# TensorE's order of work in the attention loop: one step at a time, or two steps together

## The edit

TensorE's loop goes over pairs of steps. Its order was scores i, sums i-2, fillers i; it becomes scores i, sums i-3 and i-2, fillers i and i+1, scores i+1, and then scores i+2 of the next pair. The scores of i+1 and i+2 so stand next to each other, as do the two sums and the fillers of two steps. The waits keep their meaning: scores wait for the sigmoid that frees their PSUM tile. The other engines' programs are unchanged.

```diff
-        for i in range(32 * TC + 2):
-            if i >= 2:
-                t.wait_ge(at.sg, i - 1)
-            if i < 32 * TC:
-                scores(i)
-            if i >= 2 and (i - 2) % (2 * TC) == 0 and i < 2 * TC * HP:
-                t.wait_ge(pr.vs, i // (2 * TC) + 1)
-            if i >= 2:
-                key_sums(i - 2)
+        def fill(i):
             b, sc = i // TC, i % TC
-            if sc == 11 and b < 32:
+            if sc == 11:
                 gate_q(b)
             if b <= 16:
                 kq_step(i)
-            if b < 16 or b == 32:
-                continue
+            if b < 16:
+                return
...
+        for i in range(0, 32 * TC + 4, 2):
+            if i >= 2:
+                t.wait_ge(at.sg, min(i - 1, 32 * TC))
+            if i < 32 * TC:
+                scores(i)
+            for e in (i - 3, i - 2):
+                if 0 <= e < 32 * TC:
+                    if e % (2 * TC) == 0 and e < 2 * TC * HP:
+                        t.wait_ge(pr.vs, e // (2 * TC) + 1)
+                    key_sums(e)
+            if i < 32 * TC:
+                fill(i)
+                fill(i + 1)
+                if i >= 2:
+                    t.wait_ge(at.sg, i)
+                scores(i + 1)
```

## The computation

```python
# x: (8, 2048, 1024); attn_a, ffn and attn_b each behind a layer norm
x = x + attn_a(_layernorm(x))            # circular binding
x = x + ffn(_layernorm(x))
x = x + attn_b(_layernorm(x))
x = x + ffn(_layernorm(x))

def attn_b(x, Wq, Wk, Wv, gq, gk, Wo, bo, ln_w, ln_b):   # 16 heads of 64
    x_norm = layernorm(x) * ln_w + ln_b
    q, k = _l2norm(split_heads(x_norm @ Wq)), _l2norm(split_heads(x_norm @ Wk))
    v = split_heads(x @ Wv)
    align = einsum('bhtd,bhsd->bhts', q, k)
    resonance = sigmoid((align - THRESH) * SHARP)
    modulation = resonance * (q @ gq)[..., :, None] * (k @ gk)[..., None, :]
    collapse = einsum('bhts,bhsd->bhtd', modulation, v)
    return merge_heads(collapse) @ Wo + bo
```

## Where the time went without the edit

| | |
|---|---|
| time, median of 3 | 1073.87 us (1071.93 to 1074.4) |
| the profiled execution: time / span of its slowest core | 1072.47 us / 1070.8 us |
| busy share of the span: PE, ACT, DVE, POOL | 87%, 64%, 38%, 32% |
| chain that ended last: PE, ACT, issue, DVE | 61%, 12%, 7%, 6% |
| sigmoids (L1550), 512 in all | 265.2 + 265.3 us busy, mean 1036 ns |
| mean granted TensorE clock, core 2 | 0.971 |

### Profiler output for the unedited kernel

The page is one execution under the profiler, slowest core; times in us unless marked ns, Lnnn a source line. Parts: engine busy times, 40 slices in busy tenths (PEclk is TensorE's granted clock), DMA queues, the critical chain, the costliest instruction groups (busy, mean ns, idle before and its releaser), DMA issues.

```text
span 1070.8 us, 17578 instructions; the slowest of 8 cores (1064.6 to 1070.8 us)
## 1 busy us (share of the span) xinstructions
PE 932.3 (87%) x5622; PEld 361.5 (34%) x5622; DVE 402.7 (38%) x763; ACT 681.8 (64%) x736; POOL 337.7 (32%) x407
## 2 busy tenths in 40 slices
PE   4489959578888878799999999999999999998885
PEld 2254534234444434223232322222233333332222
DVE  5733010255555540333333333332343444433125
ACT  4630012134545445588888888889888888889952
POOL 3334000245456543665446645442000000000000
PEclk9999979879999999899999999999999999999997
DMA  7798038003544430330221044131112121111011
GB/s 216 169 165 42 1 84 182 20 24 107 151 135 118 123 122 14 78 82 22 60 61 41 26 92 103 41 97 45 40 40 80 41 79 40 74 46 40 1 60 79
DMA packets 35405, 81.38 MB, mean 76 GB/s; under 512 B 13555, under 2 KB 14067, under 8 KB 34294
## 3 DMA queue, kind: packets, MB, share of 16 engines
q1 hardware_dynamic: 19142, 68.70, 21.7%
q0 software_dynamic: 16176, 11.57, 8.3%
HBM read 73.72 MB, written 17.57 MB: 85 GB/s over the span
## 4 chain that ended last, share of the span: by engine, by line
PE 61%; ACT 12%; issue 7%; DVE 6%; POOL 5%; DMA 4%; DVEq 4%; SPq 0%; ACTq 0%; POOLq 0%
PE pP L1015 11%; ACT xt L1550 10%; PE pP L879 9%; PE pA L1002 6%; PE pB L1002 5%; PE pP L1039 5%; PE pA L829 3%; PE pP L764 3%; DVEq L1161 2%; PE pB L845 2%; DMA xt<-x 2%; POOL Wb L457 2%; PE pP L624 1%; DVE st L1159 1%; PE pA L813 1%
## 5 line engine op out<-in xcount | busy, mean ns | idle before, releaser
L1550 ACT ACTIVATE xt<-pA 128x1024 bf16<-128x1024 f32 x256 | 265.2, 1036 | 42.8 <-PE pA L1002 40.2
L1550 ACT ACTIVATE xt<-pB 128x1024 bf16<-128x1024 f32 x256 | 265.3, 1036 | 42.5 <-PE pB L1002 40.1
L1015 PE MATMUL pP<-xt,act 128*64 128x512 bf16 x1024 | 208.3, 404 | 0.7 <-ACT xt L1550 0.7
L879 PE MATMUL pP<-fmA,Wb 128*128 128x512 bf16 x384 | 117.3, 387 | 2.3 <-DVE act L1311 2.3
L1002 PE MATMUL pA<-act,act 64*128 64x512 bf16 x512 | 100.4, 386 | 16.4 <-ACT xt L1550 10.2
L1002 PE MATMUL pB<-act,act 64*128 64x512 bf16 x512 | 100.4, 387 | 8.1 <-ACT xt L1550 7.0
L468 POOL TENSOR_TENSOR rr<-rr,mhalf 128x16 f32<-128x16 f32 (+1 forms) x24 | 91.4, 3810 | 21.0 <-DVE rr L1284 20.3
L1015 PEld LDWEIGHTS pP<-xt,act 128*64 128x64 bf16 x1024 | 56.1, 106 | 117.1 <-issue 117.1
L344 POOL TENSOR_SCALAR veps<-mvD 128x1 f32<-128x1 f32 x16 | 3.5, 218 | 291.7 <-DVE mvD L1162 291.7
L492 POOL TENSOR_TENSOR handle<-act 128x512 bf16<-128x512 bf16 x48 | 49.9, 1039 | 141.1 <-DVE act L1311 97.9
L1311 DVE TENSOR_SCALAR act<-pP,qkb 128x512 bf16<-128x512 f32 x48 | 35.9, 748 | 96.7 <-PE pP L879 95.8
(11 more groups left out here) (189 smaller groups left out, 1200.7 us busy)
## 6 DMA issues: line engine op xcount, KB each, us to landing
xt<-x SPq DMA_DIRECT2D x32, 512.0 KB, 6.5
xb<-xt SPq DMA_DIRECT2D x16, 512.0 KB, 7.4
xt<-rn SPq DMA_DIRECT2D x16, 512.0 KB, 6.2
xt<-rn SPq DMA_DIRECT2D x32, 256.0 KB, 3.9
xt<-xb SPq DMA_DIRECT2D x16, 512.0 KB, 3.6
y<-xt SPq DMA_DIRECT2D x16, 512.0 KB, 2.8
act<-bWk SPq DMA_DIRECT2D x8, 512.0 KB, 5.0
act<-bWq SPq DMA_DIRECT2D x8, 512.0 KB, 5.4
```

What stands on the lines that cost most here:

```text
L879: mm = t.matmul(chunk_ps(n), W_[:, 1024 * dc + 128 * hp:1024 * dc + 128 * (hp + 1)], fmA[:, T * dc + 512 * c:T * dc + 512 * (c + 1)], star ...
L1015: mm = t.matmul(pP1[64 * a:64 * a + 64, 512 * (b % 2):512 * (b % 2) + 512], act1[:, 1024 * sc + 128 * hp + 64 * a: 1024 * sc + 128 * hp + ...
L1550: s.activation(RB[:, 1024 * (i % 4):1024 * (i % 4) + 1024], psab(i)[:], AF.Sigmoid, bias=-THRESH * SHARP, scale=SHARP).then_inc(at.sg, 1)
```

## Measured

Run time went up by 1.4%.

The changed kernel takes 1089.5 us against 1074.1 us before: 1.0141 times as long, with a 95% interval of 1.0118 to 1.0164. Both times are medians of four executions, of which one each fell into a slower state of the chip (1168.1 and 1156.2 us); the ratio compares the other three. The page of its profiled execution shows TensorE with less busy time (899.5 us for 932.3) and a longer span.

A forecast was written before the change was run, and what follows sets the result against it. TensorE was taken to set the attention's pace; pairs would free 80 us, only partly cashed because of the tie to ScalarE, leaving some 4% of about 570 us, 24 us. Forecast 1050 us, between 1020 and 1080.

The forecast's parts named there:

- That TensorE set the pace and lost 0.11 us at each change: Attention: TensorE busy 538.59 of 560 us, losing some 0.11 us at each of three split changes per step.
- The 80 us that pairs would free: TensorE's attention loop: three split changes per two steps instead of six free 0.33 us per pair, over 256 pairs.
- The loop through ScalarE: Attention: first scores of a pair to second scores of the next take at least 0.55 + 0.92 + 1.19 = 2.66 us.
- The step that failed is the average: Whole attention, about 570 us: pairs with fewer fillers gain less, so on average some 4% less, 24 us.
- The second term at fault: Attention's second half: fillers following one another more closely may wait for VectorE, a few tenths of a us per block.
- The way to the other side: Attention: 0.11 us paid at every new weight pair, nothing saved, tie to ScalarE costs; 1090 us; slower had chance 0.20.
- the closer tie to ScalarE: Attention: two scores side by side tie TensorE closer to ScalarE, costing about 3% if nothing is saved.

## Afterwards

### Why the prediction was wrong

The forecast was 1050 us, 24 us faster; the kernel became 15 us slower (1089.5 us). The main cause is the wait of the second of two neighbouring scores for ScalarE's sigmoid: 0.54 us between the two on average where 0.22 us would do, 81 us over the attention, where one step at a time lost 26 us to the same wait. With 4 us more in the pairs without fillers this wait grew by 59 us, against 73 us that pairs save. The waits of the fillers (TensorE's other matmuls in the loop) for VectorE, the second cause, rose from 5.3 to 20.0 us by the waits view; by the starts of the matmuls the fillers cost some 26 us more. Read by starts, 73 us saved and 59 and 26 us paid leave the attention some 12 us longer; by the median of the cores it is 9 us.

Three comparisons show that the scores decide. Where the second scores were moved away from the first and all else was left in pairs, the kernel took 1058.2 us, faster than before, with the waits for VectorE no smaller. Where instead the fillers were parted and the scores left side by side, it stayed at 1090.4 us. And with half the sigmoid left out the attention became 26 us shorter one step at a time (558.2 for 584.3 us), but 67 us shorter in pairs (526.6 for 593.5 us), so that pairs won by 32 us what they lose by 9 us with the whole sigmoid.

**That TensorE set the pace and lost 0.11 us at each change between the row-split, the column-split and the whole array: right in the main.** Two scores in a row start 0.22 us apart, four sums take 0.55 us; before, scores took 0.32 us and two sums 0.34 us. The Trainium skill says in "TensorEngine Tiling (Array Packing)", section "Tiling Modes", that a change of the tiling mode drains TensorE; the trace agrees, with some 0.1 us each time. In the 154 steps without fillers, though, TensorE waited for ScalarE already.

**The 80 us that pairs would free: about right.** (0.33 us times 256 pairs is 84.) 26 us for the scores (0.10 us per pair) and 32 us for the sums (0.125 us per pair) were there in every pair. The 0.11 us of the fillers was not: only 355 of 512 steps have fillers, in 214 groups after the change, so 141 changes fell away and not 256, 16 us. That makes 73 us.

**The loop through ScalarE, at least 2.66 us from the first scores of a pair, over two sigmoids, to the second scores of the next: the mechanism was right, and its length too.** Where the second scores waited, 2.63 us passed (median of 165 pairs).

**The step that failed is the average: "Averaged over the attention's about 570 us I expect some 4% less".** The sum was worked out for one kind of pair, which just meets the loop's bound, and carried over to all with a discount. If every pair just met the bound, the mean distance around the loop would be 2.63 us. It was 2.88 us. Pairs have unequal fillers: 165 of 254 were held at the bound and idled, while 89 had more work than the bound allows and took 3.1 us (median). A long pair earns nothing for the short one behind it, since there are only two score tiles and the second scores of a pair stand, in TensorE's order, before work that could have filled the wait. A round of the loop holds the distance between two neighbouring scores twice, and 1.79 us of TensorE's other work on average; with that work spread evenly the distance would be 0.42 us and not 0.54. Over 254 pairs that is 31 us on the slowest core and 28 us on core 0, most of the 33 us by which the attention (median of the cores) missed the forecast.

**The second term at fault is the waits for VectorE: named, but priced too low.** The prediction allowed a few tenths of a us per block in the second half, some 5 us. The waits inside the attention rose by 7 us in the second half and by another 7 us in the first, where it had allowed none. They do not hide behind the wait for the sigmoid: a pair that waits for VectorE is a long pair, and part of the unevenness is theirs. With half a sigmoid they are 27 us against 7, and with only the scores moved apart 22, one reason why those runs gained less than I had expected (1058.2 us where it was 1025, and 32 us where it was 70 to 90).

How the two share the miss can only be estimated, by replaying the loop with the pairs' lengths of core 0: second scores 0.225 us behind the first, but not before 2.63 us have passed around the loop. That gives 586 us for 254 pairs, where 588 were measured and the old order took 577. With pairs all alike it gives 560, with the added waits for VectorE taken out of the uneven pairs 566, with both 548. No run shows these three.

**The way to the other side had the right time, 1090 us, for a wrong reason.** It supposed that the 0.11 us is paid at every new pair of weights; the 0.22 us between scores show that it is not. What came true is its second half, the closer tie to ScalarE, at a much higher price than the 3% (17 us) that it allowed on top of no saving: 59 us, set against a saving of 73. That the time fits is luck.

Not forecast at all was the clock. The slowest core was granted 0.97 on average in three stretches of 60 us, and 1.00 before; its attention is 5.5 us longer than the median of the cores (599.0 against 593.5). That is a third of the 15 us, by the traces of one execution of each kernel; no run holds the clock still, so this share is read and not proved, and what made the clock fall there is open, since other cores were busy no more and kept it.

### What to carry to other kernels

Putting matmuls of the same split next to each other saves about 0.1 us per change avoided, but look at what each matmul waits for: do it with the ones that wait for nothing recent (here the sums), and keep those that reuse a double-buffered PSUM tile apart, with other work in between. Check a loop bound between two engines against the shortest and the longest round, not the mean: with two buffers, as here, a round over the bound earns nothing for the round below it. And compare a wait with what the old order lost to it (here 81 us with 26), or the cause looks larger than it is. The Trainium skill warns in "TensorEngine Tiling (Array Packing)", section "Performance Considerations", that tiling speeds up TensorE and not the reading of PSUM; here ScalarE's reading took back some 59 of the 73 us that TensorE gained.

### What the runs showed of the hardware

TensorE's granted clock can cost one core of eight more than the others, although all run the same program: in the changed kernel's execution the cores' spans go from 1071.5 to 1088.0 us, and the longest has the lowest granted clock.

```profile
core 3: 1071.5 us, clock 0.976
...
core 7: 1088.0 us, clock 0.962
```

Part of that is when a core reaches its attention (436 to 446 us), and 5.5 us is the attention itself. Before, the spans went from 1064.6 to 1070.8 us.
